# Expert blocks of a routed layer begun beside the routing, two per slot, in place of all blocks after it

## The chip, the cores and the metric

One Trainium2 chip, 8 cores. Each core runs the same program on its own two batch rows (2 × 2048 tokens of 1024 values, float32) and holds its own copy of all weights; the cores exchange nothing. The metric is the device time in microseconds of the slowest core, lower is better. TensorE is the matrix engine, VectorE, ScalarE and GpSimd compute on vectors, SyncE and ScalarE issue plain transfers, and GpSimd issues the indirect ones (DVE, ACT, POOL and SP in the profile). TensorE's granted clock is given as a share: 1.00 is 2.4 GHz, 0.50 is 1.2 GHz.

## The reference

```
mod = silu(c) @ wmod                       # 16 x 6 x 1024
ga, gb = sign * max(|.|, 0.25)             # of the third and the sixth part
h = layernorm(x) * (1 + ca) + sa
x = x + ga * (mean of h over all tokens up to this one)
h = layernorm(x) * (1 + cb) + sb
logits = h @ gate_w.T                      # 8 experts
top-2 of the softmax, weights not renormalized
x = x + gb * sum over the two experts e of w_e * (h @ expert_w[e].T + expert_b[e])
```

All in float32, with D = 1024.

## The kernel before, in words

A core has 4096 tokens, in NT = 32 tiles of 128 rows (64 of each batch row). The first stage (`mod`) computes the modulation vectors. The second runs over slots s = −1 to 33, in which each engine does its share of neighbouring tiles. TensorE: `logits(s-1)` (router matmuls, line 215), `rank(s-2)` (place of each row in its expert's list, 231), `cum(s+1)` (running sum over the tokens, 187 and 193), `flip(s)` (eight transposes, 204). VectorE: statistics, `pick` (the top two), `place` (their places in the lists), `scale`, `evict`. ScalarE: the root, `norm`, the copies of the transposes out of PSUM (551), the exponential. GpSimd: `base`, `shift`, and `enlist` (656), which scatters a token number and weights for each chosen row to a list in memory, `lst`, with an area for each expert. SyncE loads x, stores the attention result to `out` and the normalized rows to `h1s`.

After the last tile `schedule` on VectorE (lines 427 to 464) works out how many blocks of 128 rows each expert needs, and for each of NB = 71 blocks the row of `lst` where it begins (`rowsI`) and its expert's weight rows (`widx`). Blocks are sorted by expert and split in two sequences, taken in turn, one for each of the two weight buffers. Where a block has the same expert as the one two before, `widx` gets SKIP added, so that the transfer is issued but moves nothing.

A block j: `slots` fetches 128 list entries (668), `gather` fetches 128 rows of `h1s` by token (684), `weights_a` and `weights_b` fetch the expert's first and second half (707, 720; the second holds the bias too), TensorE transposes the rows (`turn`, 241) and multiplies (`block`, 261: 32 instructions of 128x512), ScalarE copies the transposes (587), VectorE adds the bias, multiplies by the gate vector `Gt` (471) and adds the old rows (`finish`, 482 to 491), which `base_rows` fetched from `out` (696); `put` scatters the result to `out` (729). `base_rows(j)` waits until `put(j-1)` has landed, since two blocks can hold the same token. `weights_a(j)` waits for the first half of block j − 2 on TensorE, `weights_b(j)` for its end. All indirect transfers are issued by GpSimd, in the order of its program, on one queue. The weights of the first two blocks are loaded by plain transfers during the first tiles (lines 612 and 811).

Only the functions that the diff touches and their callers are printed:

Of the kernel before, what the change touches and what calls it, by code (L numbers as in the profile page):

```python
# [15 lines left out]
E = 8  # L16
KC = 8
# [6 lines left out]
NBP = NB + 1  # L24
EVEN = (NB + 1) // 2
LROWS = E * CAPV + NBP * 128
# [5 lines left out]
FIRST = (0, 4)  # L32
# [10 lines left out]
C_IB = C_EPS + 1  # L43
C_RB = C_IB + NBP
C_EV0 = C_RB + NBP
C_N = C_EV0 + 2

# [14 lines left out]
def build_nc():  # L62
# [25 lines left out]
    rstB = sb("rstB", [128, 128], BF16)  # L88
# [13 lines left out]
    hT = sb("hT", [128, 2 * D])  # L102
    hG = sb("hG", [128, 2 * D])
# [24 lines left out]
    posI = sb("posI", [128, 2 * NT], I32)  # L128
    cntI = sb("cntI", [128, 8], I32)
# [4 lines left out]
    rows = sb("rows", [128, NBP])  # L134
    rowsI = sb("rowsI", [128, NBP], I32)
    ev = sb("ev", [128, NBP + 2])
    tb = sb("tb", [128, NBP])
    eq = sb("eq", [128, NBP])
    widx = sb("widx", [128, NBP], I32)
    lt = sb("lt", [128, 4 * 4], I32)  # L140
# [4 lines left out]
    pL = ps[4]  # L145
    pR = ps[5]
    pY = ((ps[0], ps[1]), (ps[4], ps[5]))
# [6 lines left out]
    names = ("p_mod p_tri p_lo p_tr p_lg p_rk p_rest p_T p_mA p_mB "  # L154
             "v_pro v_st1 v_st2 v_rs v_xm v_mul v_ev v_sm v_gt v_pos v_sc v_G v_o "
             "a_silu a_abs a_sq a_z a_ex a_cp a_hc a_t0 g_xb g_h1 "
             "d_const d_cc d_wm0 d_wm1 d_wm2 d_x0 d_x1 d_x2 d_xs0 d_xs1 d_hs0 d_hs1 d_hs2 "
             "d_gb d_li d_ls d_L0 d_L1 d_L2 d_L3 d_H0 d_H1 d_X0 d_X1 "
             "d_WP d_WA0 d_WA1 d_WB0 d_WB1 d_S").split()
# [5 lines left out]
    def tensor_program(eng):  # L165
# [17 lines left out]
        def cum(i):  # L183
            s = i % 2
            pe.wait_ge(S["v_xm"], 3 * (i + 1))
            for h in range(2):
                mm(acc[h][:, :], triR[:, s * 128:(s + 1) * 128],  # L187
                   xm[:, s * D + h * 512: s * D + (h + 1) * 512],
                   start=(i == 0), stop=True,
                   skip_group_check=True).then_inc(S["p_tri"], 1)  # L190
            for h in range(2):
# [6 lines left out]
        def flip(i):  # L198
            s = i % 3
            pe.wait_ge(S["g_h1"], i + 1)  # L200
            if i:
                pe.wait_ge(S["a_cp"], 2 * i)
            for k in range(KC):
# [16 lines left out]
        def rest(i):  # L220
            s = i % 2
            pe.wait_ge(S["v_pos"], 4 * i + 1)
            mm(pR[:, 0:E], rstB[:], sel[:, s * 8:(s + 1) * 8],
               start=False, stop=True, skip_group_check=True).then_inc(S["p_rest"], 1)

        def rank(i):
            s = i % 2
            if i:
                rest(i - 1)
            pe.wait_ge(S["v_sm"], 6 * (i + 1))  # L230
            mm(pR[:, 0:E], sutB[:], sel[:, s * 8:(s + 1) * 8],
               start=(i == 0), stop=True, skip_group_check=True).then_inc(S["p_rk"], 1)

        def turn(j):
            s = j % 2
            pe.wait_ge(S["d_H%d" % s], 16 * (j // 2 + 1))
            pe.wait_ge(S["a_cp"], 2 * NT)
# [8 lines left out]
        def block(j):  # L246
            s = j % 2
            pe.wait_ge(S["a_hc"], 2 * (j + 1))
            pe.wait_ge(S["d_WA%d" % s], 16 * (j // 2 + 1))
            if j >= 2:  # L250
                pe.wait_ge(S["v_o"], 4 * (j - 2) + 2)
            else:
                pe.wait_ge(S["v_sc"], 1)
                pe.wait_ge(S["v_ev"], 2 * NT)
            for k in range(KC):
                if k == 4:
                    if j + 1 < NB:
                        turn(j + 1)
                    pe.wait_ge(S["d_WB%d" % s], 16 * (j // 2 + 1))
                for og in range(2):  # L260
                    ins = mm(pY[s][og][:, :],  # L261
                             hT[:, s * D + k * 128: s * D + (k + 1) * 128],
                             wsl[:, s * WS + k * D + og * 512: s * WS + k * D + og * 512 + 512],
                             start=(k == 0), stop=(k == KC - 1))
                if k == 3:
                    ins.then_inc(S["p_mA"], 1)
# [4 lines left out]
        cum(0)  # L271
        for s in range(NT + 2):
            if 1 <= s <= NT:
                logits(s - 1)
            if s >= 2:
                rank(s - 2)
            if s + 1 < NT:
                cum(s + 1)
            if s < NT:
                flip(s)  # L280
        rest(NT - 1)
        turn(0)
        for j in range(NB):
            block(j)


    def vector_program(eng):
# [16 lines left out]
        def mod():  # L304
# [5 lines left out]
            eng.tensor_copy(sutB[:], cst[:, C_SUT:C_SUT + 128]).then_inc(sem, 1)  # L310
            ve.wait_ge(sem, 3)
# [9 lines left out]
            ts(rstB[:], cst[:, C_SUT:C_SUT + 128], -1.0, 1.0, ALU.mult, ALU.add).then_inc(sem, 1)  # L321
# [43 lines left out]
        def pick(i):  # L365
# [3 lines left out]
            eng.max(v8[:], pL[:, 0:E]).then_inc(sem, 1)  # L369
            ve.wait_ge(sem, 6 * i + 1)  # L370
            eng.max_index(i8[:], v8[:], pL[:, 0:E]).then_inc(sem, 1)
# [6 lines left out]
            if i >= 2:  # L378
                ve.wait_ge(S["p_rest"], i - 1)
# [4 lines left out]
        def place(i):  # L384
# [14 lines left out]
            ve.wait_ge(sem, 4 * i + 3)  # L399
# [22 lines left out]

        def schedule():
            sem = S["v_sc"]
            ve.wait_ge(S["p_rest"], NT)
            ve.wait_ge(S["v_pos"], 4 * NT)
            ts(cntI[:], pR[:, 0:E], 127.0, None, ALU.add).then_inc(sem, 1)
# [7 lines left out]
            ts(dl[:], nA[:], -128.0, float(CAPV), ALU.mult, ALU.add).then_inc(sem, 1)  # L435
            eng.tensor_copy(rows[:], cst[:, C_RB:C_RB + NBP]).then_inc(sem, 1)
            eng.memset(ev[:], 0.0).then_inc(sem, 1)
            n = 7
# [5 lines left out]
            ib = cst[:, C_IB:C_IB + NBP]  # L444
            evm = ev[:, 2:2 + NBP]
# [10 lines left out]
            eng.tensor_copy(ev[:, 0:2], cst[:, C_EV0:C_EV0 + 2]).then_inc(sem, 1)  # L456
            n += 1
            ve.wait_ge(sem, n)
            eng.tensor_copy(rowsI[:], rows[:]).then_inc(sem, 1)
            tt(eq[:], evm, ev[:, 0:NBP], ALU.is_equal).then_inc(sem, 1)  # L460
# [3 lines left out]
            stt(widx[:], eq[:], SKIP, tb[:], ALU.mult, ALU.add).then_inc(sem, 1)  # L464
# [3 lines left out]
        def gates(j):  # L468
            s = j % 2
            ve.wait_ge(S["a_t0"], j + 1)  # L470
            stt(Gt[:, s * D:(s + 1) * D], gb1[:], ltf[:, (j % 4) * 4 + 2:(j % 4) * 4 + 3], t0[:],  # L471
                ALU.mult, ALU.add).then_inc(S["v_G"], 1)

        def finish(j):
            s = j % 2
            sem = S["v_o"]
            ve.wait_ge(S["p_mB"], j + 1)
            if j >= 2:
                ve.wait_ge(S["d_S"], 16 * (j - 1))
            for og in range(2):  # L480
                o = s * D + og * 512
                tt(yb[:, o:o + 512], pY[s][og][:, :],  # L482
                   wsl[:, s * WS + 8 * D + og * 512: s * WS + 8 * D + og * 512 + 512],
# [10 lines left out]
        for s in range(-1, NT + 2):  # L494
# [4 lines left out]
            if 2 <= s:  # L499
# [7 lines left out]
            if 2 <= s:  # L507
                place(s - 2)
            if 0 <= s < NT:
# [3 lines left out]
        n = schedule()  # L513
        assert n == SCHED
        ve.wait_ge(S["d_gb"], 64)
        gates(0)
        for j in range(NB):
# [4 lines left out]
    SCHED = 7 + 7 + 8 * 3 - 1 + 1 + 3 + 1  # L522


    def scalar_program(eng):
# [19 lines left out]
        def copies(i):  # L545
            s = i % 2
            if i >= 2:
                ac.wait_ge(S["p_lg"], i - 1)
# [362 lines left out]
```

## Time and profile before

| | us |
|---|---|
| median of 3 runs | 1788.97 |
| lowest, highest | 1658.29, 1799.27 |
| time of the profiled execution | 1668.96 |
| its span on the slowest core (core 6) | 1667.4 |
| spans of the eight cores | 1639.7 to 1667.4 |
| TensorE busy | 1465.2 |
| bytes moved by core 6 | 222.70 MB |

The span is the time from the first to the last instruction of the core; the time of the execution lies 1.6 us above it. The rows below are all of this one execution. Busy shares are of the span, a DMA share is the mean busy share of the core's 16 DMA engines in the stretch, and a queue's MB are those that it moved in the whole span.

### The profile page before, as it was taken

What the parts mean: (1) busy time and instruction counts of PE and PEld (TensorE: products, weight loads), DVE (VectorE), ACT (ScalarE), POOL (GpSimd) and SP (SyncE); (2) the same over time, 40 slices, a digit from 0 to 9 for tenths busy, and PEclk for the clock granted to TensorE, in tenths of its full rate; (3) what the DMA queues carried; (4) which work ended last, traced back from release to release, by engine and by line L of the source; (5) the groups of instructions that cost most, each with busy time, mean ns of one, the idle gap of its engine ahead of it and who ended that gap; (6) DMA issues with size and microseconds to landing.
All of it is one profiled execution on the core that took longest, in us unless ns stands there. A gap on an engine that the chain in (4) does not pass through costs nothing.

```text
span 1667.4 us, 14263 instructions; the slowest of 8 cores (1639.7 to 1667.4 us)
## 1 busy us (share of the span) xinstructions
PE 1465.2 (88%) x4120; PEld 723.8 (43%) x4120; DVE 708.3 (42%) x1416; ACT 323.3 (19%) x472; POOL 679.3 (41%) x558
## 2 busy tenths in 40 slices
PE   5895877777777549999999999999999999999996
PEld 2342444344444324444444444444444444444442
DVE  0105777877778523333332333332433232433332
ACT  0001333344434311111111111111111111111110
POOL 0002445555444334444434444434544434544441
PEclk9786677877777669999999999999999999999998
DMA  7679466755554113333264433355433355333334
GB/s 235 222 240 299 117 114 114 130 114 124 106 131 107 64 51 107 108 114 97 84 241 133 139 101 102 102 181 182 127 100 114 105 187 179 117 122 106 101 90 137
DMA packets 73149, 222.70 MB, mean 134 GB/s; under 512 B 31200, under 2 KB 31328, under 8 KB 68704
## 3 DMA queue, kind: packets, MB, share of 16 engines
q0 software_dynamic: 55440, 134.08, 25.1%
q1 hardware_dynamic: 15616, 65.17, 16.7%
q10 hardware_dynamic: 2016, 22.55, 4.0%
q8 instruction: 34, 0.56, 0.2%
q14 instruction: 43, 0.35, 0.1%
HBM read 462.72 MB, written 71.58 MB: 320 GB/s over the span
## 4 chain that ended last, share of the span: by engine, by line
PE 72%; DMA 7%; issue 7%; POOL 6%; DVE 5%; ACT 2%; ACTq 0%; DVEq 0%; POOLq 0%; SPq 0%
PE ps L261 55%; PE ps L215 6%; PE ps L178 5%; PE ps L241 4%; POOL h L649 4%; DMA wsl<-wmod 2%; DMA hG<-h1s,lt 2%; POOL slots L656 2%; PE ps L204 2%; PE ps L187 2%; ACT hT L551 2%; DMA xt<-x 1%; DMA out<-yb,lt 1%; DVE prod L393 1%; DVE st L333 1%
## 5 line engine op out<-in xcount | busy, mean ns | idle before, releaser
L261 PE MATMUL ps<-wsl,hT 128*128 128x512 f32 x2272 | 990.0, 594 | 3.0 <-DMA wsl<-WA,widx 1.9
L261 PEld LDWEIGHTS ps<-wsl,hT 128*128 128x128 f32 x2272 | 427.0, 191 | 515.1 <-issue 515.0
L482 DVE TENSOR_TENSOR yb<-ps,wsl 128x512 f32<-128x512 f32 x142 | 91.5, 686 | 579.3 <-PE ps L261 493.3
L587 ACT COPY hT<-ps 128x512 f32<-128x512 f32 x142 | 76.4, 589 | 838.8 <-PE ps L241 786.1
L696 POOL DMA_INDIRECT xr<-out,lt x71 | 74.4, 1048 | 349.5 <-DMA out<-yb,lt 349.2
L215 PE MATMUL ps<-gateT_s,hT 128*128 128x8 f32 x512 | 99.5, 332 | 63.3 <-ACT hT L551 56.2
L656 POOL DMA_INDIRECT slots<-vals,posI x64 | 69.5, 1085 | 208.2 <-DVE vals L402 198.0
L720 POOL DMA_INDIRECT wsl<-WB,widx x71 | 94.2, 1326 | 139.2 <-DVE yb L482 117.2
L643 POOL TENSOR_TENSOR xb<-xt,bbc 128x1024 f32<-128x1024 f32 x32 | 75.1, 2348 | 148.5 <-DMA xt<-x 121.5
L491 DVE TENSOR_TENSOR yb<-yb,xr 128x1024 f32<-128x1024 f32 x71 | 87.0, 1226 | 114.2 <-DMA xr<-out,lt 108.2
L178 PE MATMUL ps<-wsl,lhsC 128*128 128x512 f32 x192 | 105.8, 723 | 27.9 <-DMA vals<-vals 14.9
L215 PEld LDWEIGHTS ps<-gateT_s,hT 128*128 128x128 f32 x512 | 97.4, 292 | 70.2 <-issue 70.2
L187 PE MATMUL ps<-xm,triR 128*128 128x512 f32 x128 | 113.1, 1039 | 16.5 <-DVE xm L362 16.5
L241 PE MATMUL ps<-cst,hG 128*128 128x128 f32 x568 | 74.6, 275 | 25.8 <-DMA hG<-h1s,lt 25.7
L471 DVE SCALAR_TENSOR_TENSOR Gt<-gb,lt,t 128x1024 f32<-128x1024 f32 x71 | 90.9, 1280 | 11.6 <-issue 7.0
L241 PEld LDWEIGHTS ps<-cst,hG 128*128 128x128 f32 x568 | 66.9, 142 | 63.5 <-issue 63.5
L576 ACT ACTIVATE t<-gb,lt 128x1024 f32<-128x1024 f32 x71 | 82.2, 1158 | 61.2 <-DVE Gt L471 44.6
L488 DVE TENSOR_TENSOR yb<-yb,Gt 128x1024 f32<-128x1024 f32 x71 | 87.0, 1226 | 7.4
L684 POOL DMA_INDIRECT hG<-h1s,lt x71 | 77.6, 1093 | 27.1 <-issue 22.4
L729 POOL DMA_INDIRECT out<-yb,lt x71 | 72.9, 1026 | 33.1 <-issue 20.7
L668 POOL DMA_INDIRECT lt<-slots,rowsI x71 | 69.5, 979 | 36.2 <-issue 25.5
L542 ACT ACT_TABLE_LOAD x30 | 38.5, 1283 | 235.9 <-DVE mvs L336 235.9
(80 smaller groups left out, 965.6 us busy)
## 6 DMA issues: line engine op xcount, KB each, us to landing
wsl<-wmod ACTq DMA_DIRECT2D x11, 1536.0 KB, 8.4
xt<-x SPq DMA_DIRECT2D x32, 512.0 KB, 8.3
out<-x SPq DMA_DIRECT2D x32, 512.0 KB, 7.7
h1s<-h SPq DMA_DIRECT2D x32, 512.0 KB, 7.3
wsl<-wmod SPq DMA_DIRECT2D x5, 1536.0 KB, 8.1
wsl<-WB SPq DMA_DIRECT2D x1, 2560.0 KB, 30.6
wsl<-WB ACTq DMA_DIRECT2D x1, 2560.0 KB, 22.6
wsl<-WA SPq DMA_DIRECT2D x1, 2048.0 KB, 23.9
```

The lines of the kernel that those rows point to most:

```text
L178: ins = mm(ps[j6][:, :], lhsC[:, k * 128:(k + 1) * 128], wsl[:, r * 3072 + j6 * 512: r * 3072 + (j6 + 1) * 512], start=(k == 0), stop=(k = ...
L187: mm(acc[h][:, :], triR[:, s * 128:(s + 1) * 128], xm[:, s * D + h * 512: s * D + (h + 1) * 512], start=(i == 0), stop=True, skip_group_ch ...
L215: ins = mm(pL[:, 0:E], hT[:, s * D + k * 128: s * D + (k + 1) * 128], gateT[:, k * E:(k + 1) * E], start=(k == 0), stop=(k == KC - 1))
L241: ins = tr(pT[k // 4][:, (k % 4) * 128:(k % 4 + 1) * 128], hG[:, s * D + k * 128: s * D + (k + 1) * 128], idn)
L261: ins = mm(pY[s][og][:, :], hT[:, s * D + k * 128: s * D + (k + 1) * 128], wsl[:, s * WS + k * D + og * 512: s * WS + k * D + og * 512 + 512],
L471: stt(Gt[:, s * D:(s + 1) * D], gb1[:], ltf[:, (j % 4) * 4 + 2:(j % 4) * 4 + 3], t0[:], ALU.mult, ALU.add).then_inc(S["v_G"], 1)
L482: tt(yb[:, o:o + 512], pY[s][og][:, :], wsl[:, s * WS + 8 * D + og * 512: s * WS + 8 * D + og * 512 + 512], ALU.add).then_inc(sem, 1)
L488: tt(y, y, Gt[:, s * D:(s + 1) * D], ALU.mult).then_inc(sem, 1)
L491: tt(y, y, xr[:, s * D:(s + 1) * D], ALU.add).then_inc(sem, 1)
L576: eng.activation(t0[:], gb0[:], AF.Copy, scale=ltf[:, (j % 4) * 4 + 1:(j % 4) * 4 + 2]).then_inc(S["a_t0"], 1)
L656: eng.indirect_dma_start(out=lst[:, :], out_offset=IndirectOffsetOnAxis(posI[:, 2 * i + n:2 * i + n + 1], axis=0), in_=vals[:, i * 8 + 4 * ...
L720: eng.indirect_dma_start(out=wsl[:, s * WS + WA_N:(s + 1) * WS], out_offset=None, in_=wbh[:, :], in_offset=IndirectOffsetOnAxis(widx[:, j: ...
```

## The change

LEAD = 5 tiles are routed before the first block is chosen, and the first block is computed LAG = 8 slots in. Slots s = 8 to 35 (NU = 28) each hold two blocks, b = 2(s − 8) and b + 1, so NF = 56 blocks; slots 8 to 31 hold a tile as well, slots 32 to 35 none. `choose`, twice per slot, takes the expert with most waiting rows (`pend`), a block of 128 of them, and takes 128 off. NTL = 15 blocks remain, and these are sorted by expert and taken in two sequences by `schedule`, as all 71 were before. The total is 71 blocks, as before. The bank of each product rotates over three PSUM banks, so the halves of a block's columns are no longer computed in turn but one after the other. The transposes of a tile go to a buffer of their own. The count of rows by expert comes from a second small matmul (`onesB`) in place of the cumulative one. The plain weight loads at the start are gone; the first blocks' weights come as the others do.

```diff
+LEAD = 5
+LAG = LEAD + 3
+NU = NT - LEAD + 1
+NF = 2 * NU
+NTL = NB - NF
-EVEN = (NB + 1) // 2
+EVEN = (NTL + 1) // 2
...
# TensorE
+        def first_half(j):
+            l = j
             pe.wait_ge(S["a_hc"], 2 * (j + 1))
+            pe.wait_ge(S["d_WA%d" % (l % 2)], 16 * (l // 2 + 1))
             if j >= 2:
                 pe.wait_ge(S["v_o"], 4 * (j - 2) + 2)
+            for k in range(4):
+                product(j, 0, k)
+            if j >= 1:
+                pe.wait_ge(S["v_o"], 4 * (j - 1) + 1)
+            for k in range(4):
+                ins = product(j, 1, k)
+            ins.then_inc(S["p_mA"], 1)
...
+        for s in range(LAG + NU):
+            u = s - LAG
+            b = 2 * u
+            if u >= 0:
+                first_half(b)
+            if 1 <= s <= NT:
+                logits(s - 1)
+            if u >= 0:
+                turn(b + 1, min(s, NT))
+                second_half(b)
+            if 2 <= s < NT + 2:
                 rank(s - 2)
             if s + 1 < NT:
+                before(s + 1)
+            if u >= 0:
+                first_half(b + 1)
+            if s + 1 < NT:
+                after(s + 1)
             if s < NT:
+                flip(s, max(0, b + 2))
+            if u >= -1:
+                turn(b + 2, min(s + 1, NT))
+            if u >= 0:
+                second_half(b + 1)
+        for j in range(NF, NB):
+            first_half(j)
+            if j + 1 < NB:
+                turn(j + 1, NT)
+            second_half(j)
...
# VectorE
+        def choose(u):
+            sem = S["v_up"]
+            n = UP * u
+            ve.wait_ge(S["v_pos"], 6 * (u // 2 + LEAD - 1) + 2)
...
+            eng.max(m8[:], pend[:]).then_inc(sem, 1)
+            eng.max_index(mi[:], m8[:], pend[:]).then_inc(sem, 1)
+            eng.tensor_copy(ev[:, 2 + u:3 + u], mi[:, 0:1]).then_inc(sem, 1)
+            stt(pru[:], i8c, mi[:, 0:1], rb[:, 0:8], ALU.is_equal, ALU.mult,
+                accum_out=r0[:]).then_inc(sem, 1)
+            ts(took[:], i8c, mi[:, 0:1], 128.0, ALU.is_equal, ALU.mult).then_inc(sem, 1)
+            eng.tensor_copy(rowsI[:, u:u + 1], r0[:]).then_inc(sem, 1)
+            tt(pend[:], pend[:], took[:], ALU.subtract).then_inc(sem, 1)
+            tt(rb[:, 0:8], rb[:, 0:8], took[:], ALU.add).then_inc(sem, 1)
+            tt(eq1[:], ev[:, 2 + u:3 + u], ev[:, u:u + 1], ALU.is_equal).then_inc(sem, 1)
+            ts(tb1[:], ev[:, 2 + u:3 + u], 128.0, cst[:, C_P:C_P + 1],
+               ALU.mult, ALU.add).then_inc(sem, 1)
+            stt(widx[:, u:u + 1], eq1[:], SKIP, tb1[:], ALU.mult, ALU.add).then_inc(sem, 1)
...
+            if u >= 0:
+                if s < NT:
+                    scale(s)
+                finish(b)
+            if 2 <= s < NT + 2:
                 place(s - 2)
...
             if s + 1 < NT:
                 evict(s + 1)
+            if LAG - 2 <= s < LAG - 2 + NU:
+                choose(b + 4)
+                choose(b + 5)
+            if s == LAG - 2 + NU:
+                n = schedule()
+            if u >= 0:
+                gates(b + 1)
...
# GpSimd
-        for s in range(-1, NT + 2):
+        for s in range(-1, LAG + NU):
+            u = s - LAG
+            b = 2 * u
             if s + 2 < NT:
                 base(s + 2)
...
+            if u >= 0:
+                weights_a(b + 1)
+            if u >= -1:
+                gather(b + 2)
+            if u >= 1:
+                put(b - 1)
...
+            if u >= 0:
+                weights_b(b + 1)
+                base_rows(b)
+            if u >= -1:
+                gather(b + 3)
+            if u >= 0:
+                weights_a(b + 2)
+                if s < NT:
+                    shift(s)
+                put(b)
+                weights_b(b + 2)
+                base_rows(b + 1)
+            if 2 <= s < NT + 2:
                 enlist(s - 2)
...
+            if u >= -2:
+                slots(b + 4)
+                slots(b + 5)
...
# ScalarE and SyncE
-        eng.dma_start(out=wsl[:, 0:WA_N],
-                      in_=wah[FIRST[0] * 128:(FIRST[0] + 1) * 128, :]).then_inc(S["d_WP"], 16)
-        eng.dma_start(out=wsl[:, WS:WS + WA_N],
-                      in_=wah[FIRST[1] * 128:(FIRST[1] + 1) * 128, :]).then_inc(S["d_WP"], 16)
```

## Rows read from the trace of the kernel before

**Rows 1.** The page: span, busy shares, 40 slices, the software queue
```profile
span 1667.4 us, 14263 instructions; the slowest of 8 cores (1639.7 to 1667.4 us)
PE 1465.2 (88%) x4120; PEld 723.8 (43%) x4120; DVE 708.3 (42%) x1416; ACT 323.3 (19%) x472; POOL 679.3 (41%) x558
...
PE   5895877777777549999999999999999999999996
...
DMA  7679466755554113333264433355433355333334
...
q0 software_dynamic: 55440, 134.08, 25.1%
```

**Rows 2.** Timeline, TensorE, one tile: start us, us, engine, line
```profile
257.39 3.55 PE L215 MATMUL ps<-gateT_s,hT 128*128 128x8 f32 x16 [1.84 <-ACT hT L551]
...
260.85 3.50 PE L187 MATMUL ps<-xm,triR 128*128 128x512 f32 x4
264.18 2.27 PE L193 MATMUL ps<-xm,loR 128*128 128x512 f32 x4
267.98 1.07 PE L204 MATMUL ps<-cst,h 128*128 128x128 f32 x8 [1.53 <-POOL h L649]
271.08 3.55 PE L215 MATMUL ps<-gateT_s,hT 128*128 128x8 f32 x16 [2.04 <-ACT hT L551]
```

**Rows 3.** Windows, core 6: busy us, then PEclk, DMA share, GB/s
```profile
146.00:320.00 174.00, 131.17 (x421) 74.51 (x421) 132.53 (x376) 61.45 (x93) 84.33 (x48) 0.72 0.62 130
370.00:500.00 130.00, 93.52 (x319) 56.31 (x318) 101.58 (x295) 50.71 (x77) 67.31 (x40) 0.76 0.55 120
560.00:607.00 47.00, 11.81 (x64) 10.59 (x65) 17.76 (x93) 9.84 (x18) 18.14 (x18) 0.55 0.15 46
607.00:836.00 229.00, 229.00 (x621) 107.94 (x621) 75.32 (x76) 32.20 (x46) 97.48 (x91) 0.99 0.32 99
883.00:1110.00 227.00, 227.00 (x624) 107.40 (x623) 76.61 (x78) 34.34 (x48) 106.11 (x99) 1.00 0.35 109
1110.00:1150.00 40.00, 36.59 (x103) 16.96 (x101) 12.15 (x13) 4.34 (x6) 10.65 (x9) 1.00 0.73 264
```

**Rows 4.** The chain that ended last, in order of time: start us, us
```profile
606.70 9.79 PE ps L261 x16
617.37 13.74 PE ps L261 x32
631.98 13.74 PE ps L261 x32
...
1632.72 20.62 PE ps L261 x48
```

**Rows 5.** Groups by line, core 6: the issues of the weight transfers
```profile
L720 POOL DMA_INDIRECT wsl<-WB,widx x71 | 94.2, 1326 | 139.2 <-DVE yb L482 117.2 <-issue 13.6 <-DMA lt<-slots,rowsI 8.5
...
L707 POOL DMA_INDIRECT wsl<-WA,widx x71 | 71.9, 1013 | 27.7 <-issue 20.4 <-PE ps L261 7.3
```

**Rows 6.** The page, DMA issues: size of a set of weights, both halves
```profile
wsl<-WB SPq DMA_DIRECT2D x1, 2560.0 KB, 30.6
...
wsl<-WA SPq DMA_DIRECT2D x1, 2048.0 KB, 23.9
```

**Rows 7.** Windows with loads, core 2 (first row) and core 0, columns as in rows 3
```profile
1064.00:1076.00 12.00, 12.00 (x35) 5.77 (x34) 4.59 (x5) 2.12 (x3) 3.45 (x3) 1.00 0.99 394
...
85.00:140.00 55.00, 40.49 (x83) 16.69 (x81) 12.36 (x24) 2.66 (x4) 6.22 (x3) 0.84 0.98 328
110.00:135.00 25.00, 10.49 (x19) 4.15 (x18) 9.28 (x18) 2.66 (x4) 4.68 (x2) 0.75 1.01 344
1086.00:1101.00 15.00, 13.79 (x32) 5.62 (x30) 4.13 (x5) 1.69 (x3) 3.30 (x3) 1.00 1.00 331
```

**Rows 8.** Timeline, GpSimd of core 0, around a load of weights
```profile
1088.88 1.02 POOL L729 DMA_INDIRECT out<-yb,lt  x1 [0.30 <-issue]
1104.66 1.01 POOL L696 DMA_INDIRECT xr<-out,lt  x1 [14.75 <-DMA out<-yb,lt]
```

More of the change, by code:

```diff
@@ L128, in build_nc @@
     posI = sb("posI", [128, 2 * NT], I32)
+    pend = sb("pend", [128, 8])
+    cE = sb("cE", [128, 8])
+    rb = sb("rb", [128, 9])
+    m8 = sb("m8", [128, 8])
+    mi = sb("mi", [128, 8], U32)
+    r0 = sb("r0", [128, 1])
+    pru = sb("pru", [128, 8])
+    took = sb("took", [128, 8])
+    eq1 = sb("eq1", [128, 1])
+    tb1 = sb("tb1", [128, 1])
     cntI = sb("cntI", [128, 8], I32)
@@ L181, in mod, with before @@
                 ins.then_inc(S["p_mod"], 1)
-        def cum(i):
+        def before(i):
             s = i % 2
@@ L244, in turn, with product, second_half @@
                     ins.then_inc(S["p_T"], 1)
-        def block(j):
-            s = j % 2
+        def product(j, og, k):
+            s, w = j % 2, j % 2
+            return mm(bank(j, og)[:, :],
+                      hT[:, s * D + k * 128: s * D + (k + 1) * 128],
+                      wsl[:, w * WS + k * D + og * 512: w * WS + k * D + og * 512 + 512],
+                      start=(k == 0), stop=(k == KC - 1), skip_group_check=True)
+        def first_half(j):
+            l = j
             pe.wait_ge(S["a_hc"], 2 * (j + 1))
-            pe.wait_ge(S["d_WA%d" % s], 16 * (j // 2 + 1))
+            pe.wait_ge(S["d_WA%d" % (l % 2)], 16 * (l // 2 + 1))
             if j >= 2:
                 pe.wait_ge(S["v_o"], 4 * (j - 2) + 2)
[L252 to L266, printed above, removed]
+            for k in range(4):
[5 more added lines that the diff above has]
+            ins.then_inc(S["p_mA"], 1)
+        def second_half(j):
+            l = j
+            pe.wait_ge(S["d_WB%d" % (l % 2)], 16 * (l // 2 + 1))
+            for k in range(4, KC):
+                ins = product(j, 0, k)
+            ins.then_inc(S["p_m0"], 1)
+            for k in range(4, KC):
+                ins = product(j, 1, k)
             ins.then_inc(S["p_mB"], 1)
@@ L270, in tensor_program @@
         mod()
-        cum(0)
-        for s in range(NT + 2):
+        before(0)
+        after(0)
+        for s in range(LAG + NU):
[3 more added lines that the diff above has]
+                first_half(b)
             if 1 <= s <= NT:
                 logits(s - 1)
-            if s >= 2:
+            if u >= 0:
+                turn(b + 1, min(s, NT))
+                second_half(b)
+            if 2 <= s < NT + 2:
                 rank(s - 2)
             if s + 1 < NT:
-                cum(s + 1)
-            if s < NT:
[L280 to L284, printed above, removed]
+                before(s + 1)
[3 more added lines that the diff above has]
+                after(s + 1)
+            if s < NT:
+                flip(s, max(0, b + 2))
[8 more added lines that the diff above has]
+            second_half(j)
     def vector_program(eng):
@@ L624, in scalar_program @@
                 norm(s)
-        gate0(0)
-        hcopies(0)
-        for j in range(NB):
-            if j + 1 < NB:
-                gate0(j + 1)
-                hcopies(j + 1)
+            if u >= 0:
+                hcopies(b + 1)
+                gate0(b + 1)
+            if 0 <= s < NT:
+                copies(s)
+            if u >= -1:
+                hcopies(b + 2)
+                gate0(b + 2)
+        for j in range(NF, NB - 1):
+            gate0(j + 1)
+            hcopies(j + 1)
     def gpsimd_program(eng):
@@ L857, in make_consts @@
     cst[:, C_EPS] = EPS
-    order = np.zeros(NBP, dtype=np.int64)
-    for j in range(NBP):
+    cst[:, C_STEP + 1] = 128
+    order = np.zeros(NTL, dtype=np.int64)
+    for j in range(NTL):
         order[j] = j // 2 + (j % 2) * EVEN
-    cst[:, C_IB:C_IB + NBP] = order
-    cst[:, C_RB:C_RB + NBP] = order * 128 + p[:, None]
-    cst[:, C_EV0] = FIRST[0]
-    cst[:, C_EV0 + 1] = FIRST[1]
+    cst[:, C_IB:C_IB + NTL] = order
+    cst[:, C_RB:C_RB + NTL] = order * 128
+    cst[:, C_B9:C_B9 + 9] = CAPV * np.arange(9) + p[:, None]
     vals = np.zeros((128, NT, 2, 4), dtype=np.int32)
```

303 lines of the change are left out of this document (160 added, 143 removed).

## The prediction

> **What bounds the kernel now.** I read the page first: span, busy shares, forty slices. The profiled execution spans 1667.4 us, and TensorE is busy in 88% of it [rows 1]. The slices split it in three. The modulation matrix fills the first tenth. Then the 32 routed tiles show TensorE at 7 or 8 tenths, at a granted clock of 0.72 to 0.76 [rows 3]. From slice 15 on, the expert blocks show it at 9, at full clock. The DMA digits are 3 to 5 in that last stretch, so with blocks TensorE is the limit and the queues have room.
>
> The timeline of TensorE gives the period of a tile: the router's matmuls begin at 257.39 and again at 271.08, so 13.7 us, of which the engine computes 3.55 + 3.50 + 2.27 + 1.07 = 10.4 [rows 2]. The windows by stage give the rest [rows 3]. After the last tile there is a hole from 560 to 607 with 11.8 us of TensorE work in 47: the sorting of all rows by expert and the first gathers. The chain that ended last gives the period of a block, the distance between two pieces of 13.74 us: 631.98 − 617.37 = 14.61 us [rows 4]. 71 blocks of that are 1037 us, and 606.7 + 1037 = 1644, against 1653 seen. Weight loads hardly interrupt: the stretch 1110 to 1150, which at 264 GB/s × 40 us = 10.6 MB holds two sets of weights, has TensorE busy 36.6 of 40 us [rows 3].
>
> How often are weights loaded? Every block issues both weight transfers, 71 times each [rows 5], but an offset past the end drops those whose expert is already in the buffer. The software queue moved 134.08 MB [rows 1]. The gathered rows, old outputs and results are 3 × 8192 rows × 4096 bytes = 100.7 MB of it. The 33.4 MB left are seven sets of 2048 + 2560 KB = 4.72 MB [rows 6]. Two more sets come from the direct loads at the start. So nine sets serve 71 blocks: that is what sorting buys.
>
> **The change part by part.** Slots 8 to 35 now carry two blocks each (56 blocks), 24 of these slots beside a tile and 4 after the last one, and 15 sorted blocks remain.
>
> *What it removes.* The 47 us hole goes, less the 11.8 us of work in it. The idle part of TensorE in tiles 8 to 31 (13.7 − 10.4 = 3.3 us each) is filled, and the clock may rise there. For TensorE a common slot would be 2 × 14.6 plus a tile at full clock. The first and second triangular products are 8 instructions at the 0.43 us that a block's matmul takes (13.74 / 32), 3.4 us; eight transposes 1.07; router 3.55 at most, and some 0.4 for rank and count. That is 8.4, and a slot 37.6 us [rows 2, 4]. By TensorE alone: 257 + 24 × 37.6 + 4 × 29.2 + 15 × 14.6 + 15 = 1510 us.
>
> *What it adds: weights.* The choice takes the expert with most waiting rows. About 1280 rows wait at the first choice, 160 for each expert, and 128 are taken off the chosen one, while a slot brings some 32 to each. The expert of two blocks ago is thus far below the others, and the comparison that drops a load finds no match. I count 56 sets of 4.72 MB for the 56 blocks, and some 9 for the 15 sorted ones (eight experts over two alternating sequences), 65 in place of 9. The core's traffic goes from 222.7 MB to 222.7 + 56 × 4.72 = 487 MB.
>
> *What a set costs* depends on who else loads. Core 2, with its neighbours between loads, moved 394 GB/s in 1064 to 1076. Core 0, near 1090, with its neighbour loading too, moved 331. When all eight read the modulation matrix, core 0 moved 328 GB/s over 85 to 140 at a DMA share of 0.98, and 344 in its best 25 us [rows 7]. After the change all eight load nearly always, as over 85 to 140, and scattered rows and stores come between. I take 320 GB/s: 9.44 MB of weights per slot are 29.5 us. The ends are 24.0 us (394) and 31.5 us (300, below every full row, since writes and 4 KB pieces join).
>
> *The rest of a slot's traffic* is as before. In 607 to 836 a block without a load holds the DMA engines for 0.32 × 14.6 = 4.7 us, in 883 to 1110 for 0.35 × 14.6 = 5.1 [rows 3]: 9.8 per slot. A tile holds them for 0.55 × 13.7 = 7.5 us (370 to 500). A share includes packets that wait for memory, so the tile may be worth only its bytes, 120 × 13.7 = 1.64 MB at 320 GB/s, 5.1 us; the end above is 0.62 × 13.7 = 8.5. Sum: 29.5 + 9.8 + 7.5 = 46.8 us for a common slot against TensorE's 37.6. **The DMA engines become the bound**, and TensorE waits for weights in each slot. Without a tile it is 39.3.
>
> The Trainium skill (HBM Reference, Specifications) says that the two cores of a pair share their memory, about 358 GB/s each when both stream. By that figure, an estimate, the weights would take 26.4 us, the slot 43.7, and the whole about 1700 us. The rows above lie under it, at 328 to 344, so the sum goes by them.
>
> *What is queued behind what.* On GpSimd a block's result is scattered, and the next block's old rows wait until that has landed. On core 0 that wait was 14.75 us where a load stood ahead [rows 8]. In the new order one half of a set stands ahead of the scatter and the other is issued before the wait, so the queue has 2.62 MB (8 us) to move while GpSimd waits. I cost it at nothing beyond the DMA sum; if the cover fails it is a rival below. Behind that wait stands GpSimd's own addition for the tile (two of these and the list writes are the 7.1 us of a tile below), and behind the old rows VectorE's last addition, hence the tile's eviction, TensorE's second product and the transposes. These use up slack of TensorE that the DMA bound gives.
>
> *Small operations.* Two choices per slot are 22 VectorE instructions of about 0.2 us, 5 us with their waits. By the windows VectorE has 101.58 / 130 × 13.7 = 10.7 us per tile and 75.32 / 229 × 14.6 = 4.8 per block [rows 3]: 25 us of 47, hidden. GpSimd has 7.1 and 2 × 6.2, 20 us, ScalarE 5.3 and 2 × 2.1, both hidden. If an engine were not hidden I would see it as the releaser of TensorE.
>
> *Start and end.* Slot 8 begins with the router's matmuls of tile 7, at 257 [rows 2]. The two early loads of 4.7 MB that crowded the first tiles go: up to 6 us, taken as nothing, kept for the low end. The 15 sorted blocks are 219 us by TensorE, with nine sets 9 × 14.8 + 15 × 4.9 = 207 us by DMA; loads bunch at the front, so I add 12: 231. From the end of the last block's matmuls, 1632.72 + 20.62, to the end of the span is 14.1 us [rows 4], 15 here.
>
> Sum: 257 + 24 × 46.8 (1123) + 4 × 39.3 (157) + 231 + 15 = 1783 us of span. The execution's time was 1668.96, 1.6 above its span, so 1785. It stands against 1669, not against the median of 1788.97 from runs of 1658 to 1799; that the forecast lies near this median is chance. That is 7% slower. Its own range, at slots of 43 and 49 us, is 1675 to 1855.
>
> **The rivals.**
> 1. *The loads go a little faster.* At core 0's 344 GB/s, with block and tile at their low ends: 27.4 + 9.4 + 5.1 = 41.9 us a slot, 257 + 1006 + 147 + 228 + 17 = 1655, no difference that shows. For it: the whole case turns on some 15% of rate. Against: no stretch of mixed traffic in the trace holds 340.
> 2. *TensorE stays the bound (faster).* At the 394 GB/s of a core alone: 24.0 + 9.4 + 5.1 = 38.5 us, 251 + 924 + 134 + 219 + 17 = 1545. It decides from 41.5 us a slot down. For it: single loads cost TensorE almost nothing now. Against: they are nine, cores seldom load together, and rows 7 show the rate fall when they do. That many loads are dropped after all would give the same time; the counts above exclude it.
> 3. *The clock falls (slower yet).* Waits for weights leave TensorE with gaps. Beside tiles, at 72% busy, its granted clock averages 0.72 to 0.76; after the hole it stood at 0.55, and the first 16 matmuls of a block took 9.79 us in place of half of 13.74 [rows 3, 4]: 2.9 us for one restart. At 0.75 a slot's 37.6 us become 50, and 257 + 24 × 50 + 4 × 39.3 + 231 + 17 = 1862. Against: the slot has 9 us of slack, good for three such restarts.
> 4. *Scatter and fetch in series.* If each block pays a landing of 15.8 us (1088.88 to 1104.66) [rows 8] and then some 11 us for its fetch behind the other half, a slot is 54: about 1990 us.
>
> **How the numbers follow.** Forecast 0.60, rival 1 0.17, rival 2 0.08, rival 3 0.10, rival 4 0.05. The boundaries of 2%, about what a measurement of this kernel can tell from no change, are 1636 and 1702, which are slots of 41.5 and 43.8 us. Faster: rival 2 and four tenths of rival 1, 0.15. Within: the rest of rival 1 and the forecast's lower edge, 0.15. Slower: 0.70. Range 1645 to 1890: from inside rival 1 to beyond rival 3, with half of rival 1, most of rival 2 and rival 4 left out.
>
> **What would show it.** Right: DMA digits of 9 in slices 7 to 37, some 487 MB in all, a slot period of 44 to 49 us from one router group to the next, TensorE's waits released by the weight transfers, busy share of TensorE near 80%. Wrong in the rate: a period under 42 with DMA below 9. Wrong in the count: far fewer than 450 MB. Rival 3 would show a clock under 0.85 in the slots while weights have already landed; rival 4 GpSimd waiting for its scatters with DMA digits of 7 or less.

## The result, and the profile after

The changed kernel takes 2024.63 us (median of 4 runs, 2019.29 to 2025.37), the kernel before 1658.29 to 1799.27 in its 4. Some executions show a lower clock on the cores of one die and take longer, so the ratios, and the times given for the experiments below, leave them out (of e5 there are no others). The ratio is 1.220, with a 95% interval of 1.216 to 1.224: 22% slower. The forecast was 7% slower, 1785 us, in a range of 1645 to 1890, so the direction was right and the range missed.

The page of after, slowest core (core 2): span, busy shares, forty slices, software queue; then parts 4 and 5.

```profile
span 2022.4 us, 15510 instructions; the slowest of 8 cores (1989.7 to 2022.4 us)
...
PE 1545.4 (76%) x4120; PEld 775.2 (38%) x4120; DVE 786.8 (39%) x2212; ACT 329.3 (16%) x472; POOL 682.9 (34%) x558
...
PE   6867667778777778767787767787788877797796
...
PEclk9877688888788888878888878887889888998898
DMA  8746877777777788877777778888888779847530
...
q0 software_dynamic: 55440, 402.98, 61.6%
...
DMA 61%; issue 13%; PE 10%; POOL 9%; DVE 5%; ACT 1%; POOLq 0%; DVEq 0%; ACTq 0%
DMA out<-yb,lt 31%; DMA xr<-out,lt 13%; DMA slots<-vals,posI 13%; PE ps L266 6%; PE ps L197 3%; DMA wsl<-wmod 2%; DVE yb L569 2%; POOL lt L767 2%; DMA hG<-h1s,lt 2%; POOL xb L736 2%; POOL slots L749 2%; POOL hG L782 1%; POOL xr L793 1%; PE ps L206 1%; DMA wsl<-WA,widx 1%
...
L793 POOL DMA_INDIRECT xr<-out,lt x71 | 75.5, 1063 | 573.0 <-DMA out<-yb,lt 572.7
...
L767 POOL DMA_INDIRECT lt<-slots,rowsI x71 | 85.6, 1206 | 267.3 <-DMA slots<-vals,posI 243.9
```

TensorE fell from 88% to 76% [rows 1]. The software queue moved 402.98 MB: 100.7 MB of rows, and 302 MB of weights, which are 64 sets in place of seven. The DMA digits are 7 and 8 where 9 was forecast, although the chain is mostly transfers. Its third largest part, the landing of a tile's list writes (slots<-vals,posI), is waited for in no step of the forecast. The wait behind the scatters (line 793) is 573 us; at line 696 of the kernel before it was 349.

Windows of core 2: a long stretch of shared slots, then pieces of the slot that begins at 706. Columns as in [rows 3].

```profile
300.00:1000.00 700.00, 535.29 (x1445) 277.31 (x1444) 291.10 (x855) 124.62 (x177) 255.39 (x203) 0.84 0.79 254
...
706.00:712.00 6.00, 6.00 (x24) 5.04 (x24) 3.68 (x9) 4.94 (x8) 4.20 (x5) 0.50 0.62 169
712.00:717.00 5.00, 5.00 (x10) 2.17 (x9) 0.69 (x1) 0.30 (x1) 0.00 (x0) 0.73 0.80 227
717.00:722.00 5.00, 5.00 (x14) 2.14 (x13) 1.92 (x2) 0.00 (x0) 0.58 (x1) 1.00 1.10 422
...
747.00:752.00 5.00, 5.00 (x13) 2.22 (x12) 1.92 (x2) 0.00 (x0) 0.00 (x0) 1.00 0.95 293
752.00:757.00 5.00, 2.61 (x7) 0.82 (x5) 1.96 (x2) 0.00 (x0) 0.95 (x1) 1.00 0.10 37
757.00:761.00 4.00, 0.00 (x0) 0.00 (x0) 3.63 (x12) 0.46 (x1) 3.51 (x4) 0.75 0.08 1
```

The DMA share climbs over 0.62 and 0.80 at the head of the slot, is 0.90 or more from 717 to 752, and then stands at 0.10 and 0.08 for 9 us. The timeline of GpSimd through the same slot says why.

```profile
706.22 1.02 POOL L808 DMA_INDIRECT wsl<-WA,widx  x1 [0.16 <-issue]
...
708.85 1.02 POOL L828 DMA_INDIRECT out<-yb,lt  x1 [0.30 <-issue]
710.17 1.10 POOL L819 DMA_INDIRECT wsl<-WB,widx  x1 [0.31 <-issue]
721.42 1.11 POOL L793 DMA_INDIRECT xr<-out,lt  x1 [10.15 <-DMA out<-yb,lt]
...
732.66 1.03 POOL L828 DMA_INDIRECT out<-yb,lt  x1 [5.17 <-DVE yb L569]
734.00 1.01 POOL L819 DMA_INDIRECT wsl<-WB,widx  x1 [0.31 <-issue]
742.48 0.99 POOL L793 DMA_INDIRECT xr<-out,lt  x1 [7.47 <-DMA out<-yb,lt]
743.77 1.03 POOL L749 DMA_INDIRECT slots<-vals,posI  x1 [0.30 <-issue]
745.11 0.98 POOL L749 DMA_INDIRECT slots<-vals,posI  x1 [0.31 <-issue]
756.05 1.06 POOL L767 DMA_INDIRECT lt<-slots,rowsI  x1 [9.96 <-DMA slots<-vals,posI]
...
760.91 1.03 POOL L808 DMA_INDIRECT wsl<-WA,widx  x1 [0.16 <-issue]
```

`slots(b+4)` may read the list only when the tile's entries have landed, and `enlist` has issued these 1 us before, as the last thing in a queue that holds the second half of a set. GpSimd waits 10 us, until these and everything ahead have landed. Meanwhile it issues nothing, so nothing is left to transfer when it wakes at 756, and its two list reads and an addition for the tile pass before it issues the next half set at 761. From one first-half issue to the next the slot is 760.91 − 706.22 = 54.7 us.

I cut each trace at such issues, at the second block of slot u = 0, of the first slot without a tile, and of the first sorted blocks:

| core 2 of after | forecast | measured |
|---|---|---|
| up to the first shared slot | 257 | 265 |
| 24 shared slots | 24 × 46.8 = 1123 | 24 × 54.5 = 1309 |
| 4 slots without a tile | 157 | 169 |
| 15 sorted blocks and end | 246 | 279 |
| span | 1783 | 2022 |

So 186 of the 239 us missed lie in the shared slots.

### The profile page after: what moved, and what is told of

Its sections match the earlier page's. It is cut to its first block, busy times and chain, and to the rows that moved or that the text cites. A ratio compares the mean times of both kernels' runs of the same rounds, so it can differ in the third digit from the quotient of the medians.

```text
span 2022.4 us, 15510 instructions; the slowest of 8 cores (1989.7 to 2022.4 us)
## 1 busy us (share of the span) xinstructions
PE 1545.4 (76%) x4120; PEld 775.2 (38%) x4120; DVE 786.8 (39%) x2212; ACT 329.3 (16%) x472; POOL 682.9 (34%) x558
## 3 DMA queue, kind: packets, MB, share of 16 engines
q0 software_dynamic: 55440, 402.98, 61.6%
## 4 chain that ended last, share of the span: by engine, by line
DMA 61%; issue 13%; PE 10%; POOL 9%; DVE 5%; ACT 1%; POOLq 0%; DVEq 0%; ACTq 0%
DMA out<-yb,lt 31%; DMA xr<-out,lt 13%; DMA slots<-vals,posI 13%; PE ps L266 6%; PE ps L197 3%; DMA wsl<-wmod 2%; DVE yb L569 2%; POOL lt L767 2%; DMA hG<-h1s,lt 2%; POOL xb L736 2%; POOL slots L749 2%; POOL hG L782 1%; POOL xr L793 1%; PE ps L206 1%; DMA wsl<-WA,widx 1%
## 5 line engine op out<-in xcount | busy, mean ns | idle before, releaser
L266 PE MATMUL ps<-wsl,hT 128*128 128x512 f32 x2272 | 1053.4, 621 | 47.4 <-DMA wsl<-WA,widx 38.7
L266 PEld LDWEIGHTS ps<-wsl,hT 128*128 128x128 f32 x2272 | 450.7, 202 | 597.0 <-issue 597.0
L240 PE MATMUL ps<-gateT_s,lhsC 128*128 128x8 f32 x512 | 102.2, 337 | 160.4 <-DVE nmx L419 155.2
L215 PE MATMUL ps<-xm,loR 128*128 128x512 f32 x128 | 107.4, 986 | 131.1 <-DVE x L470 130.9
L767 POOL DMA_INDIRECT lt<-slots,rowsI x71 | 85.6, 1206 | 267.3 <-DMA slots<-vals,posI 243.9
L240 PEld LDWEIGHTS ps<-gateT_s,lhsC 128*128 128x128 f32 x512 | 100.3, 300 | 181.6 <-issue 181.6
L259 PE MATMUL ps<-cst,hG 128*128 128x128 f32 x568 | 102.5, 340 | 57.3 <-DMA hG<-h1s,lt 35.8
L647 ACT COPY lhsC<-ps 128x512 f32<-128x512 f32 x64 | 35.2, 588 | 661.9 <-PE ps L228 661.7
L259 PEld LDWEIGHTS ps<-cst,hG 128*128 128x128 f32 x568 | 88.5, 184 | 76.5 <-issue 76.5
L215 PEld LDWEIGHTS ps<-xm,loR 128*128 128x128 f32 x128 | 35.8, 303 | 190.8 <-issue 190.3
L206 PE MATMUL ps<-xm,triR 128*128 128x512 f32 x128 | 77.4, 735 | 28.8 <-DVE xm L409 28.8
```

Of the source, the lines that this page charges most:

```text
L206: mm(acc[h][:, :], triR[:, s * 128:(s + 1) * 128], xm[:, s * D + h * 512: s * D + (h + 1) * 512], start=(i == 0), stop=True, skip_group_ch ...
L215: ins = mm(acc[h][:, :], loR[:, s * 128:(s + 1) * 128], xm[:, s * D + h * 512: s * D + (h + 1) * 512], start=False, stop=True, skip_group_ ...
L240: ins = mm(pL, hTs[:, k * 128:(k + 1) * 128], gateT[:, k * E:(k + 1) * E], start=(k == 0), stop=(k == KC - 1))
L259: ins = tr(pT[k // 4][:, (k % 4) * 128:(k % 4 + 1) * 128], hG[:, s * D + k * 128: s * D + (k + 1) * 128], idn)
L266: return mm(bank(j, og)[:, :], hT[:, s * D + k * 128: s * D + (k + 1) * 128], wsl[:, w * WS + k * D + og * 512: w * WS + k * D + og * 512 ...
L767: eng.indirect_dma_start(out=lt[:, (j % 8) * 4:(j % 8) * 4 + 4], out_offset=None, in_=lst[:, :], in_offset=IndirectOffsetOnAxis(rowsI[:, j ...
```

## The experiments

Slot lengths below are of the slowest core unless said otherwise, cut in the same way.

**e1, list writes early.** If the drain is the cause, writing the list before the second half of the set should remove it.

```diff
                 put(b)
+                if s < NT + 2:
+                    enlist(s - 2)
                 weights_b(b + 2)
                 base_rows(b + 1)
-            if 2 <= s < NT + 2:
+            if u < 0 and 2 <= s < NT + 2:
                 enlist(s - 2)
```

> The list writes of a tile are issued ahead of the second half of a set of weights in place of behind it, so that GpSimd's next read of the list does not wait for the whole queue to empty. Theory A (the read of the list drains the queue once in each slot, some 10.5 us in which the DMA engines stand idle out of 55): the slots of two blocks and a tile fall from 55 to 46 or 47 us, the wait of line 767 for the list writes falls from 244 us to under 60, and the time from 2024 to about 1820 us. Rival B (the series scatter, fetch, addition, scatter sets the slot by itself, and the list wait lies beside it): under 2 us a slot, 1975 us or more. Rival C (bytes alone set it): no change beyond 1%, since the bytes are the same.

Measured: 1895.51 us, ratio 1.148 (1.138 to 1.157). The slot fell from 54.5 to 49.5 us, not to 46 or 47. Slices and window of e1, core 6:

```profile
DMA  7755779999999999999999999999999999664643
```
```profile
300.00:1000.00 700.00, 542.77 (x1581) 287.85 (x1580) 316.53 (x964) 137.19 (x196) 270.75 (x222) 0.87 0.97 282
```

The idle queue is gone, 0.97 in place of 0.79, and the drain was real: B and C fall. The wait of line 767 halved, from 243.9 to 120.9 us; under 60 was expected:

```profile
POOL lt L767 <- DMA slots<-vals,posI: 120.9, 21, 15.4
```

But the full queue moves only 282 GB/s (282 to 289 on the eight cores), where the forecast had 320. A slot's 14.2 MB at 282 are 50 us. In after, where each core paused once a slot, core 2 moved 254 / 0.79 = 322 GB/s when busy; now that none pauses, each gets less. That asks whose limit the 282 is: e5.

**e2, no loads.** In `choose`, for u ≥ 2, `widx` is the row plus SKIP.

> Blocks 2 to 55 issue both weight transfers but these move nothing: the blocks are multiplied with the weights of the first two. What it leaves out is 54 sets of 4.72 MB. If the loads are the cause, directly and as what stands ahead of every scatter, fetch and list write, the slot falls to TensorE's 38 to 41 us, and with the 15 sorted blocks as slow as they are the time is 1640 to 1680 us. If the order of the engines or the clock were the cause, the slot would stay above 48 us: 1880 us or more.

Measured: 1667.11 us in a single run, as expected for the loads as cause, but the slots are 42.1 us on the slowest core (39.6 to 42.1 on the eight), a little above the 38 to 41 expected. Without 54 of its 64 sets of weights the new order only equals the kernel before (1657 in the same call). Window, and TensorE's waits from 350 to 1150, core 1:

```profile
300.00:1100.00 800.00, 718.22 (x2130) 370.08 (x2129) 461.76 (x1303) 180.77 (x261) 376.28 (x301) 0.94 0.36 111
```
```profile
PE ps L240 <- DVE nmx L419: 66.1, 19, 4.2
PE ps L259 <- ACT lhsC L650: 16.6, 19, 0.9
```

TensorE waits 3.5 us in each slot for the pick of the tile two before, which stands on VectorE behind the addition of the last block and the statistics.

**e3, no series between blocks.** The attention result goes to its own tensor `x1s`, `base_rows` reads it without the wait on `d_S`, and `put` waits for the scatter before.

> The attention result is stored to a tensor of its own and every block fetches its old rows from there without waiting for the block before; only the scatter waits for the scatter before. What it changes is that a token's second expert overwrites the first. Theory A (the drain at the list read): the slot loses at most 3 us, since the queue still runs empty once in a slot, 1950 to 2010 us. Rival B (the series scatter, fetch, addition, scatter is what sets the slot): 45 to 47 us a slot, about 1800 us.

Measured: 1966 us (two runs, 1965.26 and 1966.96), slots of 53.3 to 53.9 us on the eight cores, as theory A has it. The window of core 7 has the queue of after (0.78), and the list wait has grown to 16 us:

```profile
300.00:1000.00 700.00, 536.15 (x1451) 277.05 (x1449) 292.33 (x859) 124.29 (x177) 254.19 (x203) 0.84 0.78 258
```
```profile
787.65 0.98 POOL L750 DMA_INDIRECT slots<-vals,posI  x1 [0.27 <-issue]
804.52 0.98 POOL L768 DMA_INDIRECT lt<-slots,rowsI  x1 [15.89 <-DMA slots<-vals,posI]
```

The chain of after shows scatter and fetch as 44% of its time. Taking their series away gave 1 us a slot, and GpSimd then waited longer for the list: the two transfers were long because of what stood ahead. The drain was left in here; that the series does not bound the slot without it either is seen in e1, where it is in place and the queue is full. In the sorted blocks it counts for more, 243 to 253 us in place of 264 to 280.

**e4, the kernel before with every load.** `SKIP = 0.0`.

> The kernel before, with SKIP = 0: every block loads its 4.72 MB although its expert is already there, 71 sets beside the two direct ones. No tile lies beside it. If the rate of 320 GB/s from the start holds and the queue stays full, a block is 14.75 + 4.9 = 19.7 us: 607 + 71 x 19.7 + 15 = 2020 us. If the landing of a scatter behind a load and the fetch after it stand in series with the load, as 15.8 + 11 us, 2525 us. If the loads went at a lone core's 394 GB/s, 12.0 + 4.7 = 16.7 us: 1808 us.

Measured: 2205.37 us in a single run, between the first two. A block takes 1235.38 − 1212.94 = 22.4 us. Timeline of GpSimd and window, core 7:

```profile
1212.94 1.01 POOL L696 DMA_INDIRECT xr<-out,lt  x1 [13.51 <-DMA out<-yb,lt]
...
1235.38 1.01 POOL L696 DMA_INDIRECT xr<-out,lt  x1 [13.72 <-DMA out<-yb,lt]
```
```profile
800.00:2100.00 1300.00, 980.56 (x2314) 440.65 (x2313) 280.67 (x287) 128.73 (x174) 361.99 (x347) 0.88 0.74 273
```

Without any tile, 71 sets cost 2205 − 1657 = 548 us. The queue empties here too, behind the scatter: the DMA share is 0.74.

**e5, odd cores without loads.** On e1: the weight rows of odd cores are moved past the end, but for the first two blocks; in the sorted blocks too.

```diff
...
+        ckk = cst.copy()
+        if k % 2:
+            ckk[:, C_STEP] += SKIP
...
```

> The kernel with the list writes ahead (e1), in which the odd cores load weights for their first two blocks alone and multiply with these from then on; the even cores do everything. What it leaves out is some 62 sets of weights on each odd core. In e1 the queue is full (DMA share 0.97) and moves only 282 GB/s, a slot of 14.2 MB takes 50 us. If two neighbouring cores share what the memory gives, the even cores speed up alone: above 330 GB/s, slots of 42 to 44 us, where the other engines bound them as in e2, and spans of 1700 to 1760 us. If the mix of small and large packets on a core's own 16 engines sets the 282, the even cores stay at 50 us a slot and above 1840 us.

Measured: 1729.66 us; in the profiled execution the even cores had spans of 1687 to 1726 us and slots of 42.8 to 43.3 us, the odd ones spans of 1591 to 1643. Core 3 did the same work without loads. Windows of core 2, then core 3:

```profile
300.00:1000.00 700.00, 630.07 (x1826) 322.77 (x1825) 372.98 (x1105) 156.39 (x225) 315.02 (x257) 0.91 0.96 327
```
```profile
300.00:1000.00 700.00, 639.67 (x1852) 321.14 (x1850) 370.94 (x1125) 157.94 (x228) 317.95 (x261) 0.91 0.42 110
```

Core 2 moves 327 GB/s at nearly the share, 0.96, at which core 6 moved 282 in e1 (0.97). The even cores of both dies did so, 319 to 327 GB/s, a little under the 330 expected, and the same bytes took 43 us a slot in place of 49.5. So the cores share something, and 282 is not the most that a core's own engines can do with this mix. That the sharing is within pairs fits this run and rows 7, but which odd core an even one shares with was not varied. The Trainium skill (HBM Reference, Specifications) has the two cores of a pair share one memory's bandwidth, about 358 GB/s each. That cores share agrees with e5; the measured share, with scatters and 4 KB rows among the loads, is 282 to 289.

**e6, order in the sorted blocks.** On e1, `weights_b(n+1)` and `gather(n+2)` go ahead of `put(n-1)` and `base_rows(n)` again.

> e1, and in the 15 sorted blocks the order of GpSimd's issues from the kernel before: the second half of the next set and the next gather go out ahead of the scatter and of the wait for its landing, not behind them. The sorted blocks take 35 to 38 us a pair in e1 in place of 29.2. If it is this order that empties the queue there, 25 to 45 us go: 1850 to 1870 us. If the loads of eight experts in 15 blocks set the pace, under 10 us: 1885 us or more.

Measured: 1879.63 us, ratio 1.119 (1.111 to 1.126) on a chip whose kernel before took 1683, not 1657, so neither times nor ratios of the two calls compare closely. The stretch itself, with the end, went from 263 to 285 us on the eight cores to 255 to 274, 8 us on average. That is the rival: the order is a small part. That loads are the larger one shows in e5: its odd cores, with the order of e1 but no loads, took 241 to 244 us, its even ones 259 to 277.

**e7 and e8, keep the expert.** On e6, an expert whose weights are in the buffer is kept while 128 of its rows wait; LEAD = 5 and 8.

```diff
...
+            ts(key[:], pend[:], 128.0, 8192.0, ALU.is_ge, ALU.mult).then_inc(sem, 1)
...
+            stt(key[:], i8c, ev[:, u:u + 1], key[:], ALU.is_equal, ALU.mult).then_inc(sem, 1)
...
+            tt(key[:], key[:], pend[:], ALU.add).then_inc(sem, 1)
...
-            eng.max(m8[:], pend[:]).then_inc(sem, 1)
+            eng.max(m8[:], key[:]).then_inc(sem, 1)
...
```

> e6, and the choice stays with the expert that the same weight buffer holds, as long as 128 of its rows wait; three more small VectorE instructions for each choice. By a count over random routings some 33 sets are loaded for the 56 blocks in place of 56. Bytes of a slot fall from 14.2 to about 10.3 MB, 36 us at 283 GB/s, below the 42 us that a slot takes without loads (e2); they come unevenly, so 44 us: 257 + 24 x 44 + 4 x 33 + 248 + 15 = 1710 us. If not the bytes but what stands ahead of each scatter in the queue sets the slot, 47 us or more: 1780 us or more.

> As e7, with LEAD = 8: three more tiles are routed alone, 50 blocks lie in 25 slots, and 21 are sorted at the end. The count gives some 15 sets for the 50 blocks. If loads were all that made the change slow, the slot is at e2's 42 us: 257 + 41 + 21 x 42 + 4 x 30 + 325 + 15 = 1640 us, 1% below the kernel before: beginning early gains next to nothing even with cheap loads, since a slot's 42 us are what a tile (13.7) and two blocks (29.2) take apart, and the gain is only the hole. If the slots could reach TensorE's 37.6 us, 1550 us.

Measured: e7 1775.39 us (one run) with 38 to 45 sets in all and slots of 45.0 to 45.9; e8 1670.70 and 1682.63 us (two runs) with 22 to 26 sets, slots of 41.5 to 43.0, beside 1682.90 for the kernel before in the same call. e7 came nearer its rival's time than to 1710, with slots between the two. For e8 the slots were as expected and the time was longer. Its profiled execution, 1682.63 us, is 43 above the sum: on the slowest core 19 in the shared slots (42.9 us), 15 in the sorted blocks and the end, 5 in the four slots. Fewer loads give time back with every step, but with so few runs e8 can't be told from the kernel before.

**e9 and e10, the pick first.** On e8, and with LEAD = 12, `pick(s - 2)` stands at the head of VectorE's slot, against the wait seen in e2.

> e8, and on VectorE the pick of a tile's two experts stands ahead of the addition of the block before, not behind it and the statistics. In e2 and e8 the router's matmuls wait some 4 us in each slot for that pick (line 420), with the transposes and two block halves of the slot behind them. If this wait lies on the path, 21 slots lose 3 to 4 us: 1590 to 1620 us on the slowest core, 4% below the kernel before. If the path runs over the additions, the scatters and the loads instead, TensorE only waits elsewhere: under 20 us of gain, 1660 us or more, no difference from the kernel before.

> e9 with LEAD = 12: some 10 sets for 42 blocks in 21 slots, 29 blocks sorted. Against e9 four slots fewer are shared, 5 sets fewer are loaded. If loads still cost in e9 (slots with two sets took 44 to 51 us in e8, slots without 38 to 45), this is level with or up to 20 us below e9; if what counts is how many tiles are covered, 10 to 25 us above.

Measured: e9 1662.59 us, ratio 0.997 (0.992 to 1.002); e10 1652.80 us, 0.995 (0.991 to 0.999), 10 below e9 as its first case had it. Both are level with the kernel before, so e9's gain missed, yet its slots are 39.0 to 40.7 us. Windows of e9, core 7: two slots without a load, then two with some:

```profile
701.00:737.00 36.00, 33.20 (x106) 17.14 (x105) 25.08 (x75) 9.78 (x14) 20.62 (x17) 0.95 0.46 132
737.00:773.00 36.00, 33.16 (x106) 16.81 (x105) 23.38 (x74) 9.68 (x14) 20.55 (x17) 0.95 0.44 132
773.00:817.00 44.00, 41.57 (x129) 20.68 (x128) 27.38 (x77) 9.68 (x14) 19.18 (x17) 1.00 0.75 185
817.00:862.00 45.00, 39.69 (x131) 20.10 (x129) 29.34 (x83) 9.76 (x14) 20.23 (x17) 1.00 0.76 240
```

A slot without a load is 36 us, near the 37.6 that the forecast gave TensorE. The gain was lost elsewhere: the first shared slot began at 323 to 336 us, in e8 at 300 to 308. The likely reason is that with the pick at the head VectorE waits for the router before it starts the statistics, in slots where nothing else fills the time; e11 tests it.

**e11 and e12, the pick first in shared slots alone.** The edit against e9:

```diff
...
-            if 2 <= s < NT + 2:
+            if u >= 0 and s < NT + 2:
                 pick(s - 2)
...
+            if u < 0 and 2 <= s < NT + 2:
+                pick(s - 2)
```

> e9, but the pick stands first only in the slots that hold blocks; in the slots before them it stays behind the statistics. In e9 the shared slots took 39 to 41 us (42 to 43 in e8), yet the first of them began at 323 to 336 us, 30 us later than in e8 (300 to 308), and the two cancelled. If that early delay is the price of the pick standing first where TensorE has nothing else to do, the start returns to 305 and the slots stay at 40: 1640 us on the chip of e9, 1.5 to 2% below e9 and 1 to 2% below the kernel before. If the slots owed their gain to the later start, nothing changes: 1665 us.

> e10 with the same correction, LEAD = 12. In e10 the first shared slot began at 394 to 412 us; eleven slots of e8's kind before it would end at 360. 35 to 45 us go if the delay is the pick's: 1615 to 1625 us, 2 to 3% below the kernel before. If nothing changes, 1660 us.

Measured: e11 1633.51 us, ratio 0.986 (0.983 to 0.989); e12 1605.28 us, ratio **0.968** (0.964 to 0.972), 10 below its range. The starts went back to 299 to 315 and to 350 to 357, as expected, and e11's slots are 38.6 to 40.4 us where e8, with the same sets on each core, had 41.5 to 43.0. e12 is 3% faster than the kernel before. Its page, core 0:

```profile
span 1603.5 us, 15502 instructions; the slowest of 8 cores (1558.6 to 1603.5 us)
...
PEclk9897777788999999899999999999999999999998
DMA  8774686776596546853375643364835663743141
...
q0 software_dynamic: 55440, 185.97, 37.0%
```

The queue carries 186 MB, 17 to 19 sets, and the clock stands at 9 in the shared slots, where it was 8 in after. Slots are 37.1 to 38.1 us.

## Why the prediction was wrong

*The count of loads, and that they set the pace:* right. 64 sets in the queue against 65 forecast, 482 MB against 487, and without 54 of them 1667 us (e2). That the DMA engines themselves would be full did not hold: their share in the slots is 0.79.

*"I cost it at nothing beyond the DMA sum":* this step failed. It weighed one wait on a landing, that of the old rows, which costs little (e3: 1 us a slot), and had the list writes only in GpSimd's busy time, about 2 us of issue. The next read of the list waits for their landing, and in the new order they are last behind a half set and followed by nothing. The queue stands idle for some 11 us of a slot (0.21 × 54.5), but moving the writes forward gave back 54.5 − 49.5 = 5 us a slot (e1), 120 us in all. Why not all 11 is not shown; the likely reason is the memory that the cores share: while one paused, others could move more.

*"I take 320 GB/s":* too high for a queue that is always full. The row it came from had all eight cores reading, but only large pieces, and in the short stretches of rows 7 the next core did less (over the same stretch, each counted from its own start, core 3 moved 96 GB/s beside core 2's 394, and core 1 moved 258 beside core 0's 331). Mixed, with every core at it, it is 282 to 289 (e1): the slot is 49.5 us with a full queue where the forecast had 46.8, 2.7 us a slot, 65 us. With the 120 this is about the 186 us that the shared slots missed. The low end of 300 was called below every full row, and was still above this.

*TensorE's 37.6 us a slot:* near the mark (36 us without loads in e9), but the slot of after could not reach it even with loads free (e2: 39.6 to 42.1). VectorE's order adds some 3.5 us of wait (e2), and changing it took some 3 us off the slot (e8 against e11, on another chip). In after the transfers set a longer slot, and what this wait costs there was not tested. In e2 3 us in each of 24 slots would be some 70 us, an estimate; this may be why free loads alone gained nothing there.

*The 15 sorted blocks:* 279 us with the end, not 246. Without loads they take 241 to 244 (odd cores of e5), so their loads cost more than the 12 us allowed for. The series of scatter and fetch behind these loads is worth 18 to 35 us (e3) and the order of issues 8 (e6); the three overlap and don't add up.

*Rivals.* Rival 4 gave a slot of 54 us and a total of 1990, nearest to the result, and the chain looks like it. Its mechanism is not what decides, and the near number is luck: e3 took the series away and left 53.6. Rival 3: the clock in the slots is 0.84, and half a block takes 9.17 us where it restarts at the low clock and 7.03 where it runs on:

```profile
710.37 9.17 PE L266 MATMUL ps<-wsl,hT 128*128 128x512 f32 x16
...
721.23 7.03 PE L266 MATMUL ps<-wsl,hT 128*128 128x512 f32 x16
```

But the slot fell to 49.5 us at 0.87 when the queue was filled (e1), and the clock rose to 0.94 when the loads went (e2): it follows the waits and does not set the slot. Rivals 1 and 2 needed 344 GB/s or more and slots of 42 us or less; e1 has 282 with the queue full.

What was left open: how the idle queue and the shared rate split exactly in after, since removing one changes the other; which cores share; and e2 with the pick first was not run.

## What to carry to other kernels

A wait on the landing of a small transfer costs what stands ahead of it in its queue, and if the engine that waits is the one that fills the queue, it can cost an idle queue as well: list every landing that an issuing engine waits for, not only those that the change speaks of. Overlapping two stages that have different limits pays only if the order that makes it possible does not give up reuse: here sorting by expert needed nine sets where the new order loaded 64. Fewer loads alone did not make it pay (e2, e8): the gain came when VectorE's order was changed as well (e11, 1.4%) and the blocks began later (e12, 3%). Take a transfer rate from a stretch with the same mix and the same number of busy cores, and let the low end go below it when there is no such stretch.

## What the runs showed of the hardware

Eight cores with full queues of 16 and 20 KB rows, 4 KB rows and scatters get 282 to 289 GB/s each; with half of them nearly without loads, the others get 319 to 327 at a DMA share of 0.94 to 0.96 (e1, e5). So the DMA share says that a core's engines are occupied, not at what rate: 0.96 and 0.97 stood for rates 16% apart. The Trainium skill (DMA: Bandwidth & Descriptors, SWDGE vs HWDGE vs iDMA) says that GpSimd's transfers have a single queue. In the trace all of them, 71 of each kind and 64 list writes, are in the one row q0, and list writes issued at 745, behind a half set of 2.6 MB issued at 734, landed at 755 (core 2 of after).
